# Group 0 of an attention and ternary feed-forward layer, put in another order on one Trainium2 core

**Trace summary.** The page is one execution under the profiler, slowest core; times in us unless marked ns, Lnnn a source line. Parts: engine busy times, 40 slices in busy tenths (PEclk is TensorE's granted clock), DMA queues, the critical chain, the costliest instruction groups (busy, mean ns, idle before and its releaser), DMA issues.

```text
span 1623.0 us, 52917 instructions
## 1 busy us (share of the span) xinstructions
PE 1597.7 (98%) x23076; PEld 797.3 (49%) x23076; DVE 1050.4 (65%) x1746; ACT 715.4 (44%) x881; POOL 346.9 (21%) x286
## 2 busy tenths in 40 slices
PE   6998999999999999999999999999999999999999
PEld 3554554545445454554545545454554445545454
DVE  7865775757667475775757667475775757667473
ACT  4373634526354351634526354352634526354351
POOL 2022121221312122121221312122121221312120
PEclk9999999999999999999999999999999999999999
DMA  8001001010110101001010110102001010110100
GB/s 331 28 2 53 28 17 39 28 54 28 46 36 2 54 28 54 28 16 40 28 54 28 42 40 2 53 28 54 28 15 41 28 54 28 40 41 3 53 2 27
DMA packets 85699, 65.02 MB, mean 40 GB/s; under 512 B 64880, under 2 KB 64880, under 8 KB 84976
## 3 DMA queue, kind: packets, MB, share of 16 engines
q1 hardware_dynamic: 85488, 61.62, 12.4%
HBM read 29.10 MB, written 16.78 MB: 28 GB/s over the span
## 4 chain that ended last, share of the span: by engine, by line
PE 92%; ACT 0%; DVE 0%; issue 0%
PE proj L338 29%; PE ud L393 28%; PE ud L354 26%; PE ov L377 4%; PE sc L366 4%; PE ud L403 0%; ACT wdT L893 0%; DVE region L718 0%
## 5 line engine op out<-in xcount | busy, mean ns | idle before, releaser
L338 PE MATMUL proj<-wq,xT 128*128 128x512 f16 x2160 | 496.1, 379 | 0.5 <-issue 0.2
L354 PE MATMUL ud<-xT,wuT 128*128 128x512 f16 x2048 | 475.6, 381 | 3.8 <-issue 3.7
L393 PE MATMUL ud<-wdT,region 128*128 128x512 f16 x2048 | 454.2, 380 | 4.3 <-ACT wdT L893 4.3
L338 PEld LDWEIGHTS proj<-wq,xT 128*128 128x128 f16 x2160 | 207.0, 98 | 248.2 <-issue 5.0
L393 PEld LDWEIGHTS ud<-wdT,region 128*128 128x128 f16 x2048 | 198.3, 98 | 237.8 <-ACT wdT L893 4.5
L354 PEld LDWEIGHTS ud<-xT,wuT 128*128 128x128 f16 x2048 | 196.9, 98 | 237.7 <-issue 7.5
L1070 POOL TENSOR_TENSOR region<-region 128x512 f32<-128x512 f32 x105 | 150.1, 1430 | 764.1 <-DVE region L683 764.1
L930 ACT ACTIVATE region<-ud 128x512 f32<-128x512 f32 x240 | 143.3, 597 | 321.3 <-PE ud L354 320.6
L676 DVE SCALAR_TENSOR_TENSOR region<-region 128x1024 f16<-128x1024 f32 x120 | 147.0, 1225 | 178.5 <-ACT region L945 178.5
L718 DVE SCALAR_TENSOR_TENSOR region<-ud,hn,region 128x512 f32<-128x512 f32 x64 | 48.0, 751 | 216.6 <-PE ud L393 216.0
L614 DVE SCALAR_TENSOR_TENSOR region<-proj,ln,bias 128x512 f32<-128x512 f32 x180 | 132.9, 738 | 85.2 <-PE proj L338 85.2
(11 more groups left out here) (141 smaller groups left out, 1206.8 us busy)
## 6 DMA issues: line engine op xcount, KB each, us to landing
out_dram<-region SPq DMA_DIRECT2D x64, 256.0 KB, 2.2
x_next<-in_L_attn_x_dram SPq DMA_DIRECT2D x15, 1024.0 KB, 5.5
region<-in_L_ffn_w_up_dram SPq DMA_DIRECT2D x4, 1024.0 KB, 14.7
region<-in_L_ffn_w_down_dram SPq DMA_DIRECT2D x4, 1024.0 KB, 14.9
region<-in_L_attn_W_qkv_dram SPq DMA_DIRECT2D x3, 1024.0 KB, 11.2
x_next<-in_L_attn_x_dram SPq DMA_DIRECT2D x4, 256.0 KB, 3.5
xT<-xs SPq DMA_TRANSPOSE x60, 2.8
bias<-in_L_attn_b_qkv_dram SPq DMA_DIRECT2D x1, 768.0 KB, 9.1
```

The lines of the kernel that those rows point to most:

```text
L338: last = pe.matmul(proj[n % 2][:], xT[:, part, c, i * P:(i + 1) * P], wq16[:, wpart, c, col * C:(col + 1) * C], start=(k == 0), stop=(k == ...
L354: last = pe.matmul(ud[f % 2][:], wuT[:, c, f * P:(f + 1) * P], xT[:, part, c, :], start=(c == 0 and part == 0), stop=(c == CC - 1 and part ...
L393: last = pe.matmul(ud[i % 2][:], hT[:, part, f, i * P:(i + 1) * P], wdT[:, f, :], start=(f == 0 and part == 0), stop=(f == FC - 1 and part ...
```

**Timings so far.**

| what | us |
|---|---|
| median of three runs | 1625.2 (1622.39 to 1625.98) |
| the profiled execution's own time | 1626.44 |
| its span, first to last instruction | 1623.0 |
| TensorE busy in the span | 1597.7 (98%) |
| VectorE busy | 1050.4 (65%) |
| ScalarE busy | 715.4 (44%) |
| GpSimd busy | 346.9 (21%) |
| TensorE busy in the first 175 us | 153.41 |
| TensorE busy from 175 to 271 us | 96.00 of 96.00 |

**Reference program.**

```python
xn = layernorm(x)
qkv = xn @ W_qkv + b_qkv            # q, k, v: 16 heads of 32 for each token
k = softmax(k, axis=-1)             # over the 32 channels of a head
attn = einsum('bnhd,bngd->bnhg', q * 32 ** -0.5, k)
attention = einsum('bnhg,bngd->bnhd', attn, v)

def ternary_linear(x, w):
    alpha = mean(abs(w))
    w_q = sign(w) * (abs(w) > 0.5 * alpha)
    return einsum('bsd,fd->bsf', x / (rms(x) + 1e-8), w_q)

h = gelu(ternary_linear(xn, w_up))  # w_up 2048 x 512, w_down 512 x 2048
out = x + attention + ternary_linear(h, w_down)
```

**Modification.** Only group 0 is touched. On the DMA queue K's columns of W_qkv are loaded behind the first tile of x, ahead of the other three, and the bias behind x. TensorE begins with 48 products of the identity with itself into the bank of the scores, projects Q of tile 0 ahead of the turns of tiles 1 to 3, and takes the weight quarters in ones and twos between projections and up products, where they went in chunks of four. The up products begin once ten quarters have been turned (twelve before), wait for the copies of their own chunk, and the last quarters come behind up product 14. The four sums of w_up stand together on ScalarE ahead of the exponential of tile 1, those of w_down behind it. The normalised tiles 2 and 3 have places of their own, the sums get two other PSUM banks, and the quarters of w_up alternate between two banks. VectorE's list follows these orders, and GpSimd does two normalisations of K ahead of the low halves of x.

```diff
-        w_bank_names = [("tp0", "ud0", "ud1")[n % 3] if n < 12 else ("tp0", "tp1", "sc", "ov")[n % 4] for n in range(32)]
-        sum_bank = flat["tp1"]
+        xf0 = [xf[:, 0], xf[:, 1]] + [xs[:, n].rearrange("p a c -> p (a c)").bitcast(F32) for n in range(2)]
+        w_bank_names = [("tp0", "tp1")[n % 2] if n < 16 else ("tp0", "tp1", "sc", "ov")[n % 4] for n in range(32)]
+        sum_banks = [ud[0][:, 0:4], ud[1][:, 0:4]]
...
         def _(sp):
-            for i in range(TILES):
-                sp.dma_start(x_next[:, i], x_groups[0][:, i]).then_inc(x0_in[i], 16)
             w_rows = w_qkv.rearrange("(c p) n -> p c n", p=P)
             b_rows = b_qkv.rearrange("(a n) -> a n", a=1).partition_broadcast(P)
-            for m, col in enumerate((1, 0, 2)):
+            def load_w(m, col):
                 sp.dma_start(pre["wqkv"][:, :, col * C:(col + 1) * C],
                              w_rows[:, :, col * C:(col + 1) * C]).then_inc(wqkv_in[m], 16)
-                if m == 0:
-                    sp.dma_start(bias[:].rearrange("p a b -> p (a b)"), b_rows).then_inc(bias_in, 16)
+            sp.dma_start(x_next[:, 0], x_groups[0][:, 0]).then_inc(x0_in[0], 16)
+            load_w(0, 1)
+            for i in range(1, TILES):
+                sp.dma_start(x_next[:, i], x_groups[0][:, i]).then_inc(x0_in[i], 16)
+            sp.dma_start(bias[:].rearrange("p a b -> p (a b)"), b_rows).then_inc(bias_in, 16)
+            load_w(1, 0)
+            load_w(2, 2)
...
         @block.tensor
         def _(pe):
-            def turn_weights(chunk):
-                for n in range(4 * chunk, 4 * chunk + 4):
-                    quarter = n % 4
+            def turn_weights(first, last_one):
+                for n in range(first, last_one + 1):
+                    chunk, quarter, bank = n // 4, n % 4, w_bank_names[n]
                     if quarter == 0:
                         pe.wait_ge(masks_ready, 2 * chunk + 2)
-                    bank = w_bank_names[n]
                     if bank in w_bank_names[:n]:
                         pe.wait_ge(wt_out, n - w_bank_names[:n][::-1].index(bank))
-                    elif bank == "tp1":
-                        pe.wait_ge(pre_thr, 4)
                     elif bank == "sc":
...
                 pe.wait_ge(xf_ready, i + 1)
                 for c in range(CC):
-                    last = pe.transpose(x_banks[i][:, c * P:(c + 1) * P], xf[:, i % 2, c * P:(c + 1) * P], ident32[:])
+                    last = pe.transpose(x_banks[i][:, c * P:(c + 1) * P], xf0[i][:, c * P:(c + 1) * P], ident32[:])
                 last.then_inc(x_turned, 1)
...
             def weight_sums(n):
                 pe.wait_ge((up_sum_done, dn_sum_done)[n], 4)
-                if n == 0:
-                    pe.wait_ge(xT_ready, 2)
-                pe.matmul(sum_bank[:, 4 * n:4 * n + 4], ones32[:], (up_sums, dn_sums)[n],
-                          start=True, stop=True).then_inc(sums_done, 1)
+                pe.wait_ge(xT_ready, 4)
+                pe.matmul(sum_banks[n], ones32[:], (up_sums, dn_sums)[n], start=True, stop=True).then_inc(sums_done, 1)
...
             def first_group():
                 pe.wait_ge(consts_made, 5)
+                for n in range(48):
+                    pe.matmul(flat["sc"][:, 0:P], ident[:], ident[:], start=True, stop=True)
                 turn_x(0)
                 project_first(0, 0, 1)
+                project_first(0, 1, 0)
                 for i in range(1, TILES):
                     turn_x(i)
-                project_first(0, 1, 0)
                 project_first(0, 2, 2)
-                for n in range(1, 4):
-                    project_first(n, 0, 1)
-                    scores(0, n - 1)
-                    if n == 3:
-                        weight_sums(1)
-                    project_first(n, 1, 0)
-                    if n == 1:
-                        weight_sums(0)
-                    weigh(0, n - 1)
-                    if n == 3:
-                        turn_weights(1)
-                    project_first(n, 2, 2)
-                    if n == 2:
-                        turn_weights(0)
-                turn_weights(2)
-                scores(0, 3)
+                project_first(1, 0, 1)
+                scores(0, 0)
+                project_first(1, 1, 0)
+                weight_sums(0)
+                weigh(0, 0)
+                project_first(1, 2, 2)
+                project_first(2, 0, 1)
+                turn_weights(0, 1)
+                scores(0, 1)
+                project_first(2, 1, 0)
+                weight_sums(1)
+                turn_weights(2, 3)
+                weigh(0, 1)
+                project_first(2, 2, 2)
+                project_first(3, 0, 1)
+                turn_weights(4, 5)
+                scores(0, 2)
+                project_first(3, 1, 0)
+                turn_weights(6, 7)
+                weigh(0, 2)
+                project_first(3, 2, 2)
+                turn_weights(8, 9)
                 pe.wait_ge(xlo_ready, 4)
-                pe.wait_ge(wt_out, 12)
+                pe.wait_ge(pre_thr, 4)
+                turned = {1: (10, 11), 2: (12, 13), 3: (14, 15), 6: (16, 17), 7: (18, 19), 8: (20, 20), 9: (21, 22),
+                          10: (23, 23), 11: (24, 25), 12: (26, 27), 13: (28, 29), 14: (30, 31)}
                 for f in range(FC):
-                    if f == 4:
-                        turn_weights(3)
-                    if f == 12:
-                        pe.wait_ge(wt_out, 16)
+                    if f % 4 == 0:
+                        pe.wait_ge(wt_out, f + 4)
                     up(0, f)
+                    if f == 0:
+                        scores(0, 3)
+                    if f in turned:
+                        turn_weights(*turned[f])
                     if f == 1:
                         weigh(0, 3)
-                    if f in (7, 9, 12, 15):
-                        turn_weights({7: 4, 9: 5, 12: 6, 15: 7}[f])
                 pe.wait_ge(wt_out, 32)
                 down_phase(0)
...
             def normalise(g, i):
                 if isinstance(g, int) and g == 0:
                     dve.wait_ge(x_gain_ready, min(i, 1) + 1)
-                    if i >= 2:
-                        dve.wait_ge(x_turned, i - 1)
                 else:
                     if i == 0:
                         dve.wait_ge(x_gain_ready, g + 2)
                     wait_if_any(dve, xlo_ready, 4 * g + max(i - 1, 0))
-                dve.tensor_scalar(xf[:, i % 2], x_next[:, i], mean[:, i:i + 1], x_gain[:, i:i + 1],
+                dst = xf0[i] if isinstance(g, int) and g == 0 else xf[:, i % 2]
+                dve.tensor_scalar(dst, x_next[:, i], mean[:, i:i + 1], x_gain[:, i:i + 1],
                                   ALU.subtract, ALU.mult).then_inc(xf_ready, 1)
             def proj_to(dst, s, i, m, col, gain):
...
                 own_token()
                 ln_stats(0, 0)
                 ln_var(0, slice(0, 1), 1)
-                ln_stats(0, 1)
-                ln_stats(0, 2)
                 ln_scale(0, slice(0, 1))
                 normalise(0, 0)
-                ln_stats(0, 3)
+                for i in range(1, TILES):
+                    ln_stats(0, i)
                 ln_var(1, slice(1, TILES), 4)
                 weight_max(0, 1)
                 ln_scale(1, slice(1, TILES))
                 for i in range(1, TILES):
                     normalise(0, i)
                 first_gains()
-                for n in range(4):
+                k_first(0, 0)
+                q_first(0, 0)
+                q_turn(0, 0)
+                k_sum(0, 0)
+                weight_max(1, 0)
+                k_turn(0, 0)
+                v_first(0, 0)
+                v_turn(0, 0)
+                for n in range(1, TILES):
                     k_first(0, n)
-                    if n == 0:
-                        weight_max(1, 0)
-                    else:
-                        mask(0, n - 1)
+                    mask(0, n - 1)
                     k_sum(0, n)
                     q_first(0, n)
                     q_turn(0, n)
                     k_turn(0, n)
-                    if n == 0:
-                        weight_max(2, 2)
-                    else:
-                        out_turn(0, n - 1)
-                    if n == 2:
-                        masks(0, 1)
+                    if n == 1:
+                        threshold(0)
                     if n == 3:
-                        masks(0, 2)
+                        threshold(1)
+                    out_turn(0, n - 1)
+                    masks(0, n - 1)
                     v_first(0, n)
                     v_turn(0, n)
-                    if n >= 1:
-                        add_x(0, n - 1)
-                    if n == 1:
-                        threshold(0)
-                        masks(0, 0)
+                    add_x(0, n - 1)
+                    if n == 2:
+                        weight_max(2, 2)
                 masks(0, 3)
```

(97 more changed lines are left out.)

**Predicted.** The prediction took TensorE as the bound, with only its lost time in group 0 changing: 4.2 + 3.6 + 6.2 + 4.3 = 18.3 us, less 3 us returned, 15 us in all, giving 1610 us (1604 to 1619, 8 times in 10).

**Outcome.** Run time stayed within half a per cent, down by 0.22%.

The changed kernel takes 1620.61 us (median of 18 runs, 1618.68 to 1623.94) against 1624.99 us (18 runs): ratio 0.9978, 95% interval 0.9972 to 0.9985. It is faster by 0.2%, 4.4 us, where 15 us had been forecast. The profiled execution is the slowest of the eighteen (1623.94 us); its span is 1621.5 us, 1.5 us under that of before. What follows splits this execution, which is 3.3 us above the median.

The account below looks back on a forecast made before the run.

Parts of the forecast that it names:

- first step: Groups behind group 0: TensorE runs there without gaps, so nothing is touched; the change acts only in the first 175 us.
- four losses: TensorE's path in group 0: four losses of time, from which 18.3 us in all were to be taken back.
- start at the low clock: Start of group 0, K's first eight products: 1.3 us of start and 2.9 us of speed taken back.
- wait for the sums: Group 0, TensorE waits 3.57 us for sums on ScalarE; doing the four w_up sums together earlier removes it, 3.6 us.
- wait for the copies of w_down: Group 0, ahead of the down products: 4.3 us of waiting goes, as the last quarter comes before the last up product.
- third loss: Group 0, 3.73 us wait ahead of the up products and slow products behind; turning quarters earlier takes back 6.2 us.
- 3 us returned: Group 0: 3 us given back for TensorE waiting on ScalarE in the up products and VectorE holding up the last weighing.
- strongest rival of the prediction: Group 0: six new waits on ScalarE and VectorE, 3.7 us plus 2.5 us each, 37 us, 1644 us; slower 0.04.

**Why the prediction was wrong.**

The prediction was 1610 us, 1604 to 1619, faster; the time is 1620.61 us. The direction was right and the size wrong by more than a factor of three.

**The main cause.** The prediction's first step was that the groups behind group 0 aren't touched, and so their time stays. It failed. The change puts 98 more TensorE instructions ahead of the loop, which moves the loop against the edges of the blocks in which instructions are fetched. Each of the 14 passes then fetches one block of 256 instructions more (218 instruction packets in place of 204) and takes 98.17 us in place of 97.46: 10.0 us of the 11.5 us that group 0 had gained in the profiled executions. Shown by four runs: with 96 more instructions ahead, small products that fill about the same time, the passes take 97.56 us and the kernel 1610.0 us; with 256 more, one whole block, they are slow again at 98.04 us; without the 48 ident products they take 97.51 us; and the kernel before with only those 48 products ahead has passes of 98.10 us and takes 1628.08 us. Of the 10.0 us, 4.6 us arise at the first product of the passes and 4.8 us at one block edge inside the last scores of a pass, by the starts of the products.

**Group 0.** That the four losses (start at the low clock, wait for the sums, wait ahead of the up products, wait for the copies of w_down) go away was right: all four went. For the third this was luck. The prediction put its 6.2 us (3.73 us of wait and 2.5 us of lost speed behind it) down to weight quarters that are turned too late. But in the kernel before the last copy it needs was done at 78.59 us and the first weights were loaded at 78.99 us, and the product came at 82.80 us, at a block edge. With the order of before and only the 48 ident products ahead, the up products start without a wait and the first sixteen take 3.63 us. So 6.2 of the 18.3 us forecast for the new order belong to the place of the code. For K's start 4.2 us were forecast and the first products end 4.0 us earlier. The sum of 18.3 us less 3 us returned was to be 15 us; it was 11.5. The 3 us returned were right in size, but to VectorE (1.86 us for the masks of w_down, 1.22 us for the gains of the hidden rows) and not to ScalarE or the last weighing. What was left out are stalls of 2.92, 2.10 and 0.86 us at block edges within the runs of 32 x 32 products. Behind the second of them sixteen projection products took 8.83 us where 7.13 us is usual, at a granted clock of 0.90 and 0.93 in the windows of 30 to 40 and 40 to 50 us. Left out on the other side was the lost speed behind the wait for the sums: in the kernel before the weighing and sixteen projection products behind it took 1.93 and 8.90 us, where 1.28 and 7.13 us are usual. With the edges moved by 96 instructions stalls of 0.89 and 0.21 us were left and group 0 gained 16.9 us, the 6.2 us of the third loss among them. The 15 us forecast for group 0 are thus near what it can gain, in part by luck, and what failed is that the place of the code was taken to cost nothing, before and after.

**How the stalls come about.** A run of 64 products of 32 x 32 in float32 is 256 instructions in 1.25 to 1.29 us, a packet of instructions takes 0.9 to 1.5 us on the queue. In the changed kernel's longest stall (2.92 us, from 26.5 us on) a packet starts only at 26.9 us, while the DMA engines move 403 GB/s; in the 3.73 us of the kernel before, from 79.1 us on, one starts only at 80.3 us. A block can so be used up about as fast as the next one comes. That this is what makes the stalls is argued, not shown: the queue doesn't say for which engine a packet is. The Trainium skill, "Runtime: NRT & Kernel Launch", section "Instruction fetch mechanics", says that instructions are fetched in blocks of 256, and that a taken branch to a block outside the window forces a fetch before work goes on. By that rule, the trace agrees: the stalls of the changed kernel's group 0 stand behind 455, 711 and 1991 instructions, multiples of 256 apart, and others at the first product behind the loop's branch. The same section calls the crossing of an edge mostly hidden. Of the dozen crossings in a pass of the changed kernel only one stalls, for 0.35 us on average, which agrees; in group 0 single crossings cost up to 3.73 us, and there the measurement decides.

**What stays open.** Which edges stall. I had expected only those some 230 instructions into a run of small products; without the ident products five others stalled, three of them 68 to 222 instructions in, so that this kernel took 1617.46 us and not 1608. What sets the time at which a fetch starts was not found. In the loop the stall at the first product and the one in the last scores are long in the same three kernels, so it isn't shown which of them the additional block makes.

The strongest rival of the prediction, six new waits on ScalarE and VectorE as long as those of before, did not come: the two new ones of size took 3.1 us together.

**What to carry to other kernels.**

Before a forecast says that a loop isn't touched, count what the change puts ahead of it on the engine that bounds the kernel: here a loop of 2,922 instructions cost 0.7% more or less by its place alone. Cut the span of both traces at the passes, and compare the instruction packets; a stall named "issue" where nothing is waited for can be one of fetching, and its place in the list, counted by 256, tells. Look at this before such a stall is put down to the order of the work, as the third loss was. A few dozen tiny products ahead, which move the edges and take a microsecond or so, are a cheap test, and here, 56 small ones in place of 8 large ones, they brought 10.6 us.

**What the hardware showed that was not expected.**

The place of unchanged loop code changed a pass by 0.5 to 0.7 us of 97.5, and moved on by one block of 256 instructions the passes were slow again (98.17 and 98.04 us). Within the first 90 us, stalls at block edges lasted from 0.2 to 3.7 us. The 48 products on ident alone made K's first products take 3.70 us in place of 6.60 in the kernel before, and still made that kernel slower by 3.4 us as a whole.
